# Vision block on one core: the last tile's store in two halves from two queues, and the last unit's identity products ahead of unit 6's output

## The chip, the core and the metric

The kernel runs on one core of a Trainium2 chip. A core has TensorE (matmuls, into PSUM banks), VectorE, ScalarE, GpSimd and SyncE (SP, which here only issues transfers and waits). Engines run their own instruction streams and meet through semaphores. Transfers between memory and SBUF are issued by SP and ScalarE, each on a queue of its own (q1 is SP's, q10 is ScalarE's in the profile), and are carried out by 16 DMA engines. The metric is the device time of one execution in microseconds; lower is better.

## What is computed

A patch embedding, an attention block and a second attention block with gated low-rank terms in its projection, each with a residual and a layer norm. Tokens are 32 images of 16 patches, 512 in all, with 192 features and 12 heads of 16. Both edits concern the tail: context, output projection, residual, layer norm and the store. The reference, cut to that:

```python
h = _L0_tok_ref(x, W, b, pos_emb)                 # patches @ W + b + pos_emb
h = _layernorm(h + _L0_attn_ref(h, ...))          # block 1
h = _layernorm(h + _L0_ffn_ref(h, ...))           # block 2

def _layernorm(x, axis=-1, eps=1e-05):
    m = jnp.mean(x, axis=axis, keepdims=True)
    v = jnp.var(x, axis=axis, keepdims=True)
    return (x - m) / jnp.sqrt(v + eps)

# _L0_ffn_ref, its end:
    attn = softmax(q @ k^T * SCALE)
    out = attn @ v
    return out @ Wproj.T + bproj
```

## The kernel before

512 tokens are four tiles of 128 rows (TILES = 4). A unit is one tile in one block: units 0 to 3 are block 1, units 4 to 7 are block 2 (UNITS = 8, LAST = 7). The kernel is written in engine streams, so the order of the code inside one engine's block is the order in which that engine runs; between engines only semaphores order the work.

For each unit TensorE turns h into hT, makes keys, queries and values, scores, the context (line 729), and the output projection (line 740). The function output(u) multiplies cxT (the turned context, made by VectorE on line 459) by the output weights. For units 0 to 5 VectorE adds the residual afterwards. For units 6 and 7 TensorE adds it itself: residual(u) multiplies hT by the identity (line 748) into the same PSUM bank as output(u), starting the accumulation there. output_bank gives G for unit 6 and V for unit 7. In the trace each fp32 matmul is two passes, so residual is four matmul rows and output is four.

The end of TensorE's stream (lines 790 to 797) is: values(7), context(6), residual(6), eight idle products, context(7), output(6), residual(7), output(7). output(u) waits for cxT_ok; context(7) waits for the turned probabilities and for the values of unit 7. Residual(7) waits only for queries that were made long before.

Layer norm of unit 6: ScalarE's moments(6) reads bank G (lines 353 and 356) once output(6) has signalled late_y_ps; GpSimd makes veps (line 264) and rstd by a power of -0.5 (line 267); VectorE normalizes (line 502). Layer norm of unit 7: VectorE takes bn_stats, bn_aggr and veps (lines 481, 486, 489) once output(7) has raised late_y_ps to 2; GpSimd makes rstd of unit 7 right behind that of unit 6; VectorE normalizes (line 499). VectorE's stream ends with moments(7), last_normed(6), last_normed(7); each last_normed raises last_ok by one.

SP stores each tile with one transfer of 128 rows of 768 bytes (line 209), waiting for norm_ok or last_ok, and at the end waits for out_done, 16 for each of the four stores. ScalarE's stream ends with moments(6).

Of the kernel before, what the change touches and what calls it, by code (L numbers as in the profile page):

```python
# [11 lines left out]
P = 128  # L12
# [5 lines left out]
TOKENS = IMAGES * NTOK  # L18
TILES = TOKENS // P
UNITS = 2 * TILES  # L20
LAST = UNITS - 1
# [40 lines left out]
def slot(h):  # L62

    return SLOT.index(h // GROUP) * GROUP + h % GROUP


def tower(nc, xw_d, posb_d, w1_d, w2_d, gw_d, lb_d, bias_d, bb_d, out_d):
    with ExitStack() as ctx:
        def sb(name, shape, dtype=F32):
            return ctx.enter_context(nc.sbuf_tensor(name, shape, dtype))  # L70
# [4 lines left out]
        def sem(name):  # L75
            return ctx.enter_context(nc.semaphore(name))
# [21 lines left out]
        h = sb("h", [P, UNITS + TILES, D])  # L98
# [58 lines left out]
                             "squares_ok", "first_veps_ok", "first_kxb_ok")]  # L157
        mask_ps, mask_ok, mask_in, bc_ps, last_vy_ok, last_ok, out_done = [
            sem(n) for n in ("mask_ps", "mask_ok", "mask_in", "bc_ps", "last_vy_ok", "last_ok", "out_done")]
        late_y_ps, late_kxb_ok, late_veps_ok = [sem(n) for n in ("late_y_ps", "late_kxb_ok", "late_veps_ok")]  # L160

        def embedding_bank(g):
# [8 lines left out]
        def output_bank(u):  # L171
            return {LAST: V, LAST - 1: G}.get(u, Y)

        def context_bank(u):
            return QK if u == LAST else CX
# [16 lines left out]
        @block.sync  # L192
        def _(sp):
            sp.dma_start(xw[:, 0, 0:XA], xw_d[0, :, 0:XA]).then_inc(xw_in[0], 16)
            sp.dma_start(xw[:, 2], xw_d[2]).then_inc(xw_in[2], 16)
            sp.dma_start(xw[:, 4], xw_d[4]).then_inc(xw_in[4], 16)
            sp.dma_start(w1[0:HALF, :, 0:VC], w1_d[:, :, 0:VC]).then_inc(w1qk_in, 16)
            sp.dma_start(weights[ONE:ONE + 1, 1, :], bias_d).then_inc(bias_in, 16)
            sp.dma_start(w1[0:HALF, :, VC:WC], w1_d[:, :, VC:WC]).then_inc(w1vo_in, 16)
            sp.dma_start(gw[0:HALF], gw_d).then_inc(gw_in, 16)  # L200
            sp.dma_start(weights[HALF:HALF + EXPERTS, 0, WC:WC + OC], bb_d).then_inc(bb_in, 16)
            sp.dma_start(lb[:], lb_d).then_inc(lb_in, 16)
            sp.dma_start(w2[0:HALF], w2_d).then_inc(w2_in, 16)
            for g in range(TILES):
                if g < TILES - 2:
                    sp.wait_ge(norm_ok, TILES + g)
                else:
                    sp.wait_ge(last_ok, g - TILES + 3)
                sp.dma_start(out_d[g * P:(g + 1) * P, :], h[:, UNITS + g]).then_inc(out_done, 16)
            sp.wait_ge(out_done, 16 * TILES)  # L210

        @block.gpsimd
        def _(pool):
# [75 lines left out]
        def _(act):  # L289
# [34 lines left out]
            def values(u):  # L324

                act.wait_ge(v_ps, u + 1)
                if u == 0:
                    act.wait_ge(vy_ready, PAIRS)
                if u >= 2:
                    act.wait_ge(cx_ps, u - 1)  # L330
                for m in range(PAIRS // 2 if u == LAST else 0, PAIRS):
                    last = act.activation(vy[32 * m:32 * m + 32, u % 2, :, m, 0:HD],  # L332
                                          V[32 * m:32 * m + 32, 0:D].rearrange("p (h d) -> p h d", h=HEADS), ACT.Copy)
                last.then_inc(vy_ok, 1)
# [10 lines left out]
            def moments(u):  # L345

                if u == LAST - 1:
                    act.wait_ge(late_y_ps, 1)
                    out = G[:, 0:D]
                else:  # L350
                    act.wait_ge(y_ok, u + 1)
                    out = y[:, u]
                act.activation(y_less[:, 2 * u - 2], out, ACT.Copy, scale=-1.0 / D,
                               accum_out=less_mean[:, u]).then_inc(mean_ok, 1)
                act.wait_ge(mean_ok, u)
                act.activation(y_less[:, 2 * u - 1], out, ACT.Square, bias=less_mean[:, u],  # L356
                               accum_out=squares[:, u]).then_inc(squares_ok, 1)
# [48 lines left out]
            exps(LAST)  # L406
            values(LAST)
            moments(LAST - 1)

        @block.vector  # L410
        def _(dve):
# [164 lines left out]
        def _(pe):  # L576
            def idle_products(n):
                for _ in range(n):
                    pe.matmul(T[:, 0:P], idle[:], idle[:], start=True, stop=True)  # L579
# [134 lines left out]
            def context(u):  # L714
                pe.wait_ge(pT_ok, u + 1)
                pe.wait_ge(vy_ok, u + 1)
                if u == LAST:
                    pe.wait_ge(last_vy_ok, 1)
                else:
                    pe.wait_ge(kxa_ok, u + 2)  # L720
                    if u >= 1:
                        pe.wait_ge(cx_ok, u)
                for c in range(CC):
                    for s in range(CS):
                        for a in range(CA):
                            hd = 2 * CA * c + CS * a + s
                            out = context_bank(u)[32 * a:32 * a + 32, c * CS * CXW:(c + 1) * CS * CXW]\
                                .rearrange("p (m s d) -> p m s d", m=PAIRS, s=CS)[:, :, s, :]
                            last = pe.matmul(out, probT[:, u, slot(hd)], vy[:, u % 2, hd], start=True, stop=True)  # L729
                last.then_inc(cx_ps, 1)  # L730

            def output(u):
                w = w1 if u < TILES else w2
                pe.wait_ge(cxT_ok, u + 1)
                if u == 0:
                    pe.wait_ge(emb_ok, TILES)
                elif u < LAST - 1:
                    pe.wait_ge(y_ok, u)
                for c, rows in enumerate((HALF, ONE + 1)):
                    last = pe.matmul(output_bank(u)[:, 0:D], cxT[0:rows, u, c, :], w[0:rows, c, OC:OC + D],  # L740
                                     start=(c == 0 and u < LAST - 1), stop=(c == 1), skip_group_check=True)
                last.then_inc(y_ps if u < LAST - 1 else late_y_ps, 1)

            def residual(u):

                pe.wait_ge(q_ok, UNITS)
                for c in range(2):
                    pe.matmul(output_bank(u)[:, c * HALF:(c + 1) * HALF], hT[0:HALF, u, c, :], ident[0:HALF, 0:HALF],
                              start=(c == 0), stop=False, skip_group_check=True)
# [42 lines left out]
            residual(LAST - 1)  # L792
            idle_products(8)
            context(LAST)
            output(LAST - 1)
            residual(LAST)
            output(LAST)


# [42 lines left out]
```

## Time and profile before

| | us |
|---|---|
| median of 3 runs | 64.95 |
| lowest, highest of them | 64.79, 67.97 |
| the profiled execution's own time | 65.1 |
| its span, first to last instruction | 63.2 |
| mean granted clock of TensorE | 0.975 of full speed |

| engine | busy us | share of the span | instructions |
|---|---|---|---|
| TensorE, matmul | 57.0 | 90% | 715 |
| TensorE, weight load | 49.2 | 78% | 715 |
| VectorE | 42.5 | 67% | 120 |
| ScalarE | 35.6 | 56% | 119 |
| GpSimd | 19.9 | 31% | 48 |

Times in the trace are microseconds from the first instruction. A row of a timeline is the start, the length from that start to the end of the last of the merged instructions, the engine (PE is TensorE's matmul, PEld its weight load, DVE VectorE, ACT ScalarE, POOL GpSimd, SPq and ACTq the issuing of transfers by SP and ScalarE), the line, the operation, output and input tiles with partitions and elements, the count, and in brackets the idle time before it with what ended it. Matmuls are pipelined, so a following row can start before the one before it has ended.

### The profile page before, as it was taken

Reading aid. Unit: us, or ns where it says so; the run is one execution under the profiler, and the core shown is the slowest. Engines: PE = TensorE matmul, PEld = TensorE weight load, DVE = VectorE, ACT = ScalarE, POOL = GpSimd, SP = SyncE. Lnnn points to the kernel's source line nnn. Section 1 sums busy time; section 2 is a strip of 40 time slices with the busy share of each in tenths; the row PEclk is TensorE's granted clock in tenths of the full one; section 3 lists DMA queues with packets and bytes.
Section 4 is the critical chain, followed back from the end, with each engine's and each line's share of the span. In section 5 each row is a group of like instructions: output and inputs, shape, how many; then the busy total and the mean of one; then the engine's idle time right before and its main releaser. Section 6 shows DMA issues by size and latency. Waiting matters only on the chain.

```text
span 63.2 us, 1844 instructions
## 1 busy us (share of the span) xinstructions
PE 57.0 (90%) x715; PEld 49.2 (78%) x715; DVE 42.5 (67%) x120; ACT 35.6 (56%) x119; POOL 19.9 (31%) x48
## 2 busy tenths in 40 slices
PE   3999999999999999899999999999999999998400
PEld 3999999759794895896499779977996887788200
DVE  2810000176494998998898699769986997998460
ACT  0092000324799489598599569948993982731300
POOL 5998000300006009006700850094019200430430
PEclk9999999999999999999999999999999999999955
DMA  0799999991000000000000000000000100010012
GB/s 0 199 398 410 365 320 282 282 235 28 0 0 0 0 0 10 0 0 0 0 16 0 5 0 0 10 0 0 0 0 0 61 12 0 0 44 28 0 40 84
DMA packets 2730, 4.47 MB, mean 71 GB/s; under 512 B 281, under 2 KB 1753, under 8 KB 2722
## 3 DMA queue, kind: packets, MB, share of 16 engines
q1 hardware_dynamic: 2002, 2.95, 16.1%
q10 hardware_dynamic: 720, 1.41, 6.4%
q8 instruction: 6, 0.10, 0.6%
q14 instruction: 2, 0.02, 0.1%
HBM read 3.96 MB, written 0.39 MB: 69 GB/s over the span
## 4 chain that ended last, share of the span: by engine, by line
PE 70%; DVE 10%; ACT 6%; POOL 6%; issue 3%; POOLq 1%; ACTq 0%
PE ps_qk L641 10%; PE ps_cx L630 9%; PE ps_v L655 7%; PE ps_y L740 6%; PE ps_t L579 6%; PE ps_qk L587 4%; PE ps_cx L729 4%; PE ps_cx L587 3%; POOL kxb L253 3%; PE ps_v L587 3%; PE ps_s L710 3%; PE ps_s L696 3%; PE ps_y L587 3%; PE ps_g L666 2%; PE ps_t L602 2%
## 5 line engine op out<-in xcount | busy, mean ns | idle before, releaser
L332 ACT ACTIVATE vy<-ps_v 32x192 f32<-32x192 f32 x30 | 9.8, 328 | 0.8 <-PE ps_v L655 0.4
L253 POOL TENSOR_TENSOR kxb<-k,head 64x512 f32<-64x512 f32 x6 | 6.2, 1034 | 10.9 <-ACT k L308 10.9
L264 POOL TENSOR_SCALAR veps<-squares 128x1 f32<-128x1 f32 x6 | 1.1, 190 | 23.2 <-ACT y_less L356 23.2
L641 PE MATMUL ps_qk<-hT,weights 97*128 97x128 f32 (+2 forms) x56 | 8.2, 274 | 0.0
L641 PEld LDWEIGHTS ps_qk<-hT,weights 97*128 97x128 f32 (+2 forms) x56 | 7.4, 190 | 0.0
L655 PE MATMUL ps_v<-weights,hT 97*128 97x192 f32 (+2 forms) x32 | 6.6, 329 | 0.0
L416 DVE TENSOR_TENSOR h<-ps_qk,pos 128x192 f32<-128x192 f32 x1 | 0.4, 357 | 9.0 <-PE ps_qk L587 9.0
L630 PE MATMUL ps_cx<-hT,weights 97*128 97x128 f32 (+2 forms) x32 | 5.6, 297 | 0.4 <-DVE cx L453 0.3
L420 DVE TENSOR_TENSOR kxa<-ps_cx,head 128x512 f32<-128x512 f32 x8 | 5.5, 682 | 0.6 <-PE ps_cx L630 0.6
L630 PEld LDWEIGHTS ps_cx<-hT,weights 97*128 97x128 f32 (+2 forms) x32 | 4.2, 189 | 2.2 <-issue 1.7
L655 PEld LDWEIGHTS ps_v<-weights,hT 97*128 97x128 f32 (+2 forms) x32 | 5.0, 190 | 0.2 <-issue 0.2
L439 DVE TENSOR_REDUCE top<-ps_s 128x12 f32<-128x384 f32 x8 | 4.3, 532 | 1.2 <-PE ps_s L710 1.1
L579 PE MATMUL ps_t<-idle 128*128 128x128 bf16 x39 | 4.1, 294 | 1.0 <-DVE idle L534 1.0
L740 PE MATMUL ps_y<-weights,cxT 96*128 96x192 f32 (+1 forms) x24 | 5.0, 330 | 0.0
L729 PEld LDWEIGHTS ps_cx<-vy,probT 128*32 128x32 f32 x168 | 3.5, 109 | 1.7 <-issue 1.4
L446 DVE STREAM_TRANSPOSE probT<-prob 128x384 f32<-128x384 f32 x8 | 4.6, 576 | 0.3
L729 PE MATMUL ps_cx<-vy,probT 128*32 128x68 f32 x168 | 4.7, 226 | 0.0
L441 DVE TENSOR_TENSOR sc<-ps_s,top 128x384 f32<-128x384 f32 x8 | 4.5, 558 | 0.3
L579 PEld LDWEIGHTS ps_t<-idle 128*128 128x128 bf16 x39 | 3.8, 139 | 1.0 <-DVE idle L534 1.0
L267 POOL TENSOR_TENSOR rstd<-veps,minus_half 128x1 f32<-128x1 f32 x8 | 4.4, 549 | 0.6
L338 ACT ACTIVATE prob<-sc 128x384 f32<-128x384 f32 x8 | 4.1, 519 | 0.5 <-DVE sc L441 0.4
L361 ACT ACTIVATE mask<-ps_s 128x384 f32<-128x384 f32 x1 | 0.5, 491 | 6.8 <-PE ps_s L684 6.8
(129 smaller groups left out, 134.8 us busy)
## 6 DMA issues: line engine op xcount, KB each, us to landing
xw<-in_xw ACTq DMA_DIRECT2D x3, 352.0 KB, 6.2
xw<-in_xw SPq DMA_DIRECT2D x2, 352.0 KB, 5.1
weights<-in_w SPq DMA_DIRECT2D x2, 288.0 KB, 8.0
weights<-in_w SPq DMA_DIRECT2D x1, 576.0 KB, 9.6
out<-h SPq DMA_DIRECT2D x4, 96.0 KB, 1.6
lb<-in_lb SPq DMA_DIRECT2D x1, 288.0 KB, 7.9
xw<-in_xw SPq DMA_DIRECT2D x1, 224.0 KB, 3.1
posb<-in_posb ACTq DMA_DIRECT2D x1, 192.0 KB, 8.4
```

What stands on the lines that cost most here:

```text
L253: pool.tensor_tensor(kxb[:, u], k2[:, u].unsqueeze(1).to_broadcast([DB, GROUP, P]), head4[0:DB].unsqueeze(2).to_broadcast([DB, GROUP, P]), ...
L332: last = act.activation(vy[32 * m:32 * m + 32, u % 2, :, m, 0:HD], V[32 * m:32 * m + 32, 0:D].rearrange("p (h d) -> p h d", h=HEADS), ACT. ...
L420: dve.tensor_tensor(kxa[:, u], CX[:, K1:K1 + P].unsqueeze(1).to_broadcast([P, GROUP, P]), head4[:].unsqueeze(2).to_broadcast([P, GROUP, P] ...
L441: dve.tensor_tensor(sc[:, u], scores_ps, top[:, u].unsqueeze(2).to_broadcast([P, HEADS, PAIR]), ALU.subtract).then_inc(sub_ok, 1)
L446: dve.transpose(probT[:, u].rearrange("p h q -> p (h q)"), prob[:, u].rearrange("p h k -> p (h k)")).then_inc(pT_ok, 1)
L579: pe.matmul(T[:, 0:P], idle[:], idle[:], start=True, stop=True)
L587: last = pe.matmul(embedding_bank(g)[:, 0:D], xw[:, c, x:x + P], xw[:, c, TOKENS // 2:XA], start=(c == 0), stop=(c == FC - 1))
L630: last = pe.matmul(CX[:, K1:K1 + P], w[:, KC:KC + P], a, start=(i == 0), stop=(i == len(parts) - 1))
L641: last = pe.matmul(out[:, c:c + P], w[:, c:c + P], a, start=(i == 0), stop=(i == len(parts) - 1))
L655: last = pe.matmul(V[:, 0:D], a, w[:, VC:VC + D], start=(i == 0), stop=(i == len(parts) - 1))
L729: last = pe.matmul(out, probT[:, u, slot(hd)], vy[:, u % 2, hd], start=True, stop=True)
L740: last = pe.matmul(output_bank(u)[:, 0:D], cxT[0:rows, u, c, :], w[0:rows, c, OC:OC + D], start=(c == 0 and u < LAST - 1), stop=(c == 1), ...
```

## The change

The last tile's store is split by rows: SP sends rows 0 to 63 of the tile, and ScalarE, at the end of its stream, waits for the same normalization (last_ok at 2) and sends rows 64 to 127 on its own queue with a new semaphore half_done. SP then waits for out_done as before and for half_done. The other three stores are as before. In TensorE's stream residual(LAST) moves ahead of output(LAST - 1).

```diff
+        half_done = sem("half_done")
...
@@ sync
-                sp.dma_start(out_d[g * P:(g + 1) * P, :], h[:, UNITS + g]).then_inc(out_done, 16)
+
+                n = P // 2 if g == TILES - 1 else P
+                sp.dma_start(out_d[g * P:g * P + n, :], h[0:n, UNITS + g]).then_inc(out_done, 16)
             sp.wait_ge(out_done, 16 * TILES)
+            sp.wait_ge(half_done, 16)
@@ scalar
             values(LAST)
             moments(LAST - 1)
+            act.wait_ge(last_ok, 2)
+            act.dma_start(out_d[TOKENS - P // 2:TOKENS, :], h[P // 2:P, UNITS + TILES - 1]).then_inc(half_done, 16)
@@ tensor
             idle_products(8)
             context(LAST)
+            residual(LAST)
             output(LAST - 1)
-            residual(LAST)
             output(LAST)
```

TensorE's stream at its end, before: context(7) into bank qk, then output(6) into bank g, residual(7) and output(7) into bank v.

```order
181 L748 MATMUL ps_g<-ident,hT 128x96 x2
182 L579 MATMUL ps_t<-idle 128x128 x8
183 L729 MATMUL ps_qk<-vy,probT 32x4x17 x12
184 L740 MATMUL ps_g<-weights,cxT 128x192 x2
185 L748 MATMUL ps_v<-ident,hT 128x96 x2
186 L740 MATMUL ps_v<-weights,cxT 128x192 x2
187 L68 UNCONDITIONAL_BRANCH
```

And with the change (its lines are numbered six higher here: 754 is residual, 746 output):

```order
181 L754 MATMUL ps_g<-ident,hT 128x96 x2
182 L585 MATMUL ps_t<-idle 128x128 x8
183 L735 MATMUL ps_qk<-vy,probT 32x4x17 x12
184 L754 MATMUL ps_v<-ident,hT 128x96 x2
185 L746 MATMUL ps_g<-weights,cxT 128x192 x2
186 L746 MATMUL ps_v<-weights,cxT 128x192 x2
187 L68 UNCONDITIONAL_BRANCH
```

The two identity products into bank v have moved up by one place, between context(7) and output(6).

ScalarE's stream at its end with the change; before, its rows are the same without the DMA:

```order
83 L342 ACTIVATE prob<-sc 128x384
84 L336 ACTIVATE vy<-ps_v 32x12x16 x2
85 L357 ACTIVATE y_less,less_mean<-ps_g 128x192
86 L360 ACTIVATE y_less,squares<-ps_g,less_mean 128x192
87 L414 DMA out<-h 64x192
88 L68 UNCONDITIONAL_BRANCH
```

One transfer of 64 rows now stands between ScalarE's last moment and the end of its program.

## Rows read from the trace of the kernel before

**Rows 1.** Chain that ended last, from 56.7 us: start, length, what.

```profile
56.72 0.45 DVE cxT L459
...
57.21 0.93 PE ps_g L740 x4
...
58.62 0.42 ACT y_less L356
...
59.49 0.55 POOL rstd L267
...
60.70 0.48 DVE h L499
```

**Rows 2.** Timeline of TensorE (matmuls, weight loads), 54.5 us to its end.

```profile
54.51 0.68 PE L729 MATMUL ps_cx<-vy,probT 128*32 128x68 f32 x24
55.12 0.52 PEld L748 LDWEIGHTS ps_g<-ident,hT 96*128 96x128 f32 x4
...
55.53 0.55 PEld L579 LDWEIGHTS ps_t<-idle 128*128 128x128 bf16 x8
...
56.18 0.68 PE L729 MATMUL ps_qk<-vy,probT 128*32 128x68 f32 x24
...
57.21 0.92 PE L740 MATMUL ps_g<-weights,cxT 96*128 96x192 f32 x4 [0.35 <-DVE cxT L459]
...
57.97 0.58 PE L748 MATMUL ps_v<-ident,hT 96*128 96x96 f32 x4
...
58.39 0.84 PE L740 MATMUL ps_v<-weights,cxT 96*128 96x192 f32 x4
```

**Rows 3.** Timeline of VectorE and GpSimd, from 57.7 us.

```profile
57.79 0.44 DVE L459 STREAM_TRANSPOSE cxT<-cx 96x256 f32<-96x256 f32 x1
...
59.22 0.19 POOL L264 TENSOR_SCALAR veps<-squares 128x1 f32<-128x1 f32 x1 [3.42 <-ACT y_less L356]
59.27 0.37 DVE L481 BATCH_NORM_STATS2 st<-ps_v 128x6 f32<-128x192 f32 x1 [1.04 <-PE ps_v L740]
...
59.88 0.15 DVE L489 TENSOR_SCALAR veps<-mv 128x1 f32<-128x1 f32 x1
...
60.12 0.55 POOL L267 TENSOR_TENSOR rstd<-veps,minus_half 128x1 f32<-128x1 f32 x1
```

**Rows 4.** The last issue on SP, and landing of all four stores of line 209.

```profile
61.21 0.33 SPq L209 DMA_DIRECT2D out<-h  x1
...
DMA to landing us min/median/max: 1.6/1.6/2.5
```

**Rows 5.** SP's waits: engine, line, releaser, total us, times, longest.

```profile
SPq L68 <- DMA out<-h: 1.3, 1, 1.3
...
SPq L68 <- PEq L68: 0.2, 1, 0.2
```

**Rows 6.** Windows: length, busy of five engines, granted clock, DMA share, GB/s.

```profile
58.20:59.30 1.10, 1.03 (x8) 0.73 (x6) 0.06 (x2) 0.90 (x4) 0.08 (x1) 1.00 0.00 0
...
61.86:62.00 0.14, 0.00 (x0) 0.00 (x0) 0.00 (x0) 0.00 (x0) 0.00 (x0) 0.50 0.00 0
62.00:62.46 0.46, 0.00 (x0) 0.00 (x0) 0.00 (x0) 0.00 (x0) 0.00 (x0) 0.50 0.64 214
```

**Rows 7.** First issues; DMA queues' packets from 0.79 to 2.00 and 2.20 us.

```profile
0.79 0.39 SPq L194 DMA_DIRECT2D xw<-in_xw  x1
...
0.79 0.40 ACTq L290 DMA_DIRECT2D xw<-in_xw  x1
...
q1 hardware_dynamic: 15, 0.03, 16.5%
...
q10 hardware_dynamic: 5, 0.01, 1.0%
```

**Rows 8.** DMA queues and issues from 49.4 to 52.5 us, kind, packets, MB, share.

```profile
q8 instruction: 1, 0.02, 2.6%
...
out<-h SPq DMA_DIRECT2D x1, 96.0 KB, 2.5
```

## The prediction

> **What bounds the kernel now.** I read the page first. TensorE is busy 57.0 of 63.2 us, so the body of the kernel is matmul bound, but both edits touch only what follows 56.8 us. So the rest is read there. The chain of waits from 56.7 us on [rows 1] shows which path sets the end: VectorE turns unit 6's context (to 57.17), TensorE makes unit 6's output (57.21 to 58.14), ScalarE takes its two moments (to about 59.1), GpSimd takes veps (from 59.22) and rstd of unit 6 (59.49 to 60.04), then rstd of unit 7, VectorE normalizes unit 7 (60.70 to 61.18), and the last transfer leaves. I then read the timeline of TensorE [rows 2], and of VectorE and GpSimd [rows 3], because unit 7's own path has almost no slack: its cxT is ready at 57.79 + 0.44 = 58.23, its output ends at 58.39 + 0.84 = 59.23, its bn_stats start at 59.27 and its veps are ready at 59.88 + 0.15 = 60.03. Unit 6's rstd ends at 59.49 + 0.55 = 60.04. So the two paths meet on GpSimd within 0.01 us, and rstd of unit 7 starts at 60.12. An earlier unit 7 is worth nothing unless the 0.08 from there is the wait for veps; a later unit 6 costs nearly all of its delay.
>
> After the last VectorE instruction come 2.0 us of the span: SP issues the last transfer at 61.21 for 0.33 [rows 4], waits 1.3 for it, and 0.2 for the other engines [rows 5]. In the windows of the DMA engines [rows 6] the data of this transfer moves only from 62.00 to 62.46; it starts 0.8 after the issue began, and SP goes on at 61.54 + 1.3 = 62.84, which is 0.38 after the data. So the 1.6 from issue to landing are 0.8 before the first packet, 0.46 of data, and some 0.35 to 0.38 behind it.
>
> **The change part by part.**
>
> *The identity products of unit 7 (residual) go ahead of unit 6's output.* Four matmuls (two in fp32, each of two passes in the trace) move; none is added. Their place now: unit 7's context starts at 56.18. Unit 6 shows the spacing [rows 2]: context at 54.51, residual at 55.12, so 0.61 later; the next weight load (an idle product) starts 55.53 - 55.12 = 0.41 after that. So residual of unit 7 would start at 56.18 + 0.61 = 56.79, and its place for the next weight load is free at 57.20. Unit 6's output can't start before 57.21, when its cxT is there. The gap of 0.35 in which TensorE waited there is just filled. The cost for unit 6 is 0 by this count; the upper end is one pass of residual, 0.10 (57.97 to 58.55 holds four starts, the last pass takes 0.275, so (0.58 - 0.275) / 3 = 0.10), if the weight load of output queues behind the last pass.
>
> For unit 7, output now starts when its cxT is ready. Unit 6's output shows that: cxT to 57.17 [rows 1], start at 57.21 (0.04 later), end 0.92 later. So 58.23 + 0.04 + 0.92 = 59.19 in place of 59.23. The gain is 0.04. The residual's four passes (some 0.41) are thus taken off TensorE's stretch ahead of unit 7's output, but all but 0.04 of them lay under the wait for cxT, whose VectorE instructions don't move. GpSimd's meeting point gives on all of this 0.04 or nothing: between 0 and -0.04, and I take -0.04, since 60.12 is as far from veps (0.09) as unit 6's rstd start is from its own veps (59.49 against 59.22 + 0.19 = 59.41, so 0.08). If unit 6 is delayed by 0.10, rstd of unit 7 can move by at most that: +0.10.
>
> No PSUM bank changes: residual still writes the V bank behind unit 7's context, which waits for the last readers of V. TensorE's granted clock is still 1.00 from 58.20 to 59.30 [rows 6], which is its full level, 2.4 GHz, and the gap of 0.35 gives way to one of about 0.13 behind output of unit 6 (58.14 to 58.27), so I cost the clock at nothing.
>
> *The last tile leaves in two halves of 64 rows.* SP issues rows 0 to 63 and ScalarE rows 64 to 127, both when the last normalization is done at 61.18. ScalarE has nothing behind this wait but the end of the program, and its work ends at about 59.1. So its new wait holds nobody until the barrier; its issue, some 0.33 to 0.40, ends by 61.6, hidden by the landing at 62.8. SP waits for two semaphores now, one more instruction: 0.03, an estimate from the time that SP took to answer the last normalization (61.18 to 61.21).
>
> What do the halves save? The trace has no 64-row store, so I bound it. Work of the DMA engines: 0.64 of 0.46 us is 0.29 per engine [rows 6], about eight packets each, and both halves spread over the same 16 engines, so 0.29 stays. At best the issue scales with the rows (0.33 / 2 saves 0.17) and the rest of the data stretch, 0.46 - 0.29 = 0.17, in which engines start one after another, vanishes: -0.34, and with the extra wait -0.31. At worst the two queues disturb each other as they do at the start of the kernel [rows 7]: SP and ScalarE both issue at 0.79, for 0.39 and 0.40 in place of 0.33 (+0.07), and until 2.00 us only q1 (SP's queue) has moved packets, q10 (ScalarE's) none; it has 5 by 2.20. The second queue is up to 0.2 late, together with the wait +0.30. The ends are nearly symmetric. I take -0.02: the start of the kernel is the only row with both queues at once, but each half there was a full 128 rows and every queue was cold.
>
> By the Trainium skill, "DMA: Bandwidth & Descriptors", section "Rules for kernel authors", two transfers of disjoint partition halves serialize, because both use the same 16 engines, and one 128-partition transfer is better; what is saved is the issuing time of the sequencer. This would keep the data term at 0 and leave at most the halved issue. The same page (section on the anatomy of one DMA) puts most of a fixed 2 us into the receipt behind the last byte; here only 0.38 of 1.6 us lie behind the data, so the measurement decides.
>
> *Sum.* Against the profiled execution's own 65.1 us (span 63.2, and 1.9 around it): -0.04 - 0.02 = -0.06, so 65.04. The profiled execution stands 0.15 above the median of the runs, 64.95. So the forecast for the median is 64.89, or **64.9 us**.
>
> **The rivals.**
>
> 1. *The forecast: nothing that a measurement sees*, within 0.2 of 64.9. For it: the meeting on GpSimd [rows 3], the gap that cxT leaves anyway [rows 2], and the shared engines [rows 6]. Chance 0.62.
>
> 2. *The halves land clearly earlier.* The 0.8 before the first packet is the longest part of the landing; if it grows with the number of rows, both queues work on it at once. With the lower bound above and the 0.04 of TensorE: 64.95 - 0.31 - 0.04 = 64.6. Against it: 0.5 of the 0.8 lie behind the issue instruction, and nothing shows that they scale. Chance 0.17.
>
> 3. *The second queue is late* (slower). SP's half lands as before, ScalarE's 0.2 to 0.3 later, as its first packets do at the start [rows 7]; SP ends on half_done. 64.95 + 0.30 - 0.04 = 65.2. It decides the time from the point where ScalarE's half lands behind SP's. Against it: q1 and q10 carry 64 rows each, and no other traffic is there. Chance 0.13. This is the likeliest way to the other side.
>
> 4. *The order on TensorE delays unit 6's output* by 0.10, with the halves at -0.02: 65.0. It would be seen as output of unit 6 starting after 57.3. Chance 0.04 by itself as the larger effect.
>
> 5. *A straggler.* The first store of the kernel landed after 2.5 us in place of 1.6 [rows 8]: the stretch from its issue on holds an instruction packet of another queue (q8), a 16 engines' share of 2.6%. If an instruction packet hits one of the halves, 0.9 is added: 65.85. For it: one more instruction on ScalarE and one on SP could call for it; against it: minimum and median of the four stores are 1.6 [rows 4]. Chance 0.04.
>
> **How the numbers follow.** 2% is 1.3 us, about what a measurement of this kernel can tell from no change. No case reaches it on either side: the whole stretch from the last issue to landing is 1.6 us and the two ends of my bounds are -0.35 (-0.31 - 0.04) and +0.40 (0.30 + 0.10). Faster by over 2%: 0.02. Slower by over 2%: 0.02, a straggler together with a late queue. Within 2%: 0.96. For the range I take rivals 2 and 3 in: from 64.6 to 65.2, and since single runs of before lie between 64.79 and 64.95 except one at 67.97, I put the upper end at 65.3. The straggler and half of rival 4's tail are left out, less than 0.2 together.
>
> **What would show it.** Residual of unit 7 starts at 56.8 and TensorE is idle for some 0.13 just ahead of unit 7's output, which starts at 58.27,, while output of unit 6 still starts at 57.21; a start past 57.3 is rival 4. Output of unit 7 ends at 59.19, rstd of unit 7 starts at 60.08, the last normalization at 60.66. If rstd stays at 60.12, GpSimd keeps the gain. Of the transfer: both issues at about 61.2, the landing of each 1.5 to 1.7 later, data in a stretch of about 0.46. A data stretch of 0.3 and landings of 1.3 are rival 2; q10's packets starting 0.2 behind q1's are rival 3. The prediction is wrong if SP's last wait is below 1.1 or above 1.6, or if the chain no longer ends through GpSimd.

## The result: slower by about one per cent, and the profile after

| | us | ratio to before |
|---|---|---|
| forecast | 64.9 (64.6 to 65.3) | |
| the change, first timing, 4 runs | 66.09 (65.41 to 66.87) | 1.0138 [1.0080, 1.0196] |
| before, beside it, 4 runs | 65.09 (64.79 to 67.97) | |
| the change, timed again, 12 runs | 65.89 (65.18 to 66.47) | 1.0087 [1.0041, 1.0133] |
| before, beside that, 23 runs | 65.34 (64.73 to 66.31) | |

By the ratios the change is slower, by 0.9 us in the first timing and by 0.6 us in the longer one. The ratios leave out executions in the chip's slower state, which the medians keep, so the two differ a little. The cost is within 2% as forecast, but the time is outside the forecast's range, and on the side to which the third and the fifth rival pointed (the fourth too, with 65.0, by less than a measurement sees). The profiled execution took 65.8 us, its span 63.9 in place of 63.2.

The timeline of the changed kernel from 56.2 us on (start, length, engine, line, operation, in brackets the idle time before and what ended it) answers to [rows 2], [rows 3] and [rows 4]:

```profile
56.27 0.67 PE L735 MATMUL ps_qk<-vy,probT 128*32 128x68 f32 x24
...
56.81 0.44 DVE L465 STREAM_TRANSPOSE cxT<-cx 96x256 f32<-96x256 f32 x1
...
56.88 0.69 PE L754 MATMUL ps_v<-ident,hT 96*128 96x96 f32 x4
...
57.40 0.84 PE L746 MATMUL ps_g<-weights,cxT 96*128 96x192 f32 x4
...
57.88 0.44 DVE L465 STREAM_TRANSPOSE cxT<-cx 96x256 f32<-96x256 f32 x1
...
58.38 0.92 PE L746 MATMUL ps_v<-weights,cxT 96*128 96x192 f32 x4
...
60.77 0.48 DVE L505 TENSOR_SCALAR h<-ps_v,mv,rstd 128x192 f32<-128x192 f32 x1
61.28 0.57 ACTq L414 DMA_DIRECT2D out<-h  x1
```

Everything here starts 0.09 later than before (56.27 against 56.18 for unit 7's context); that is from the embedding, not from the change, and I come back to it. Counted from the start of unit 7's context, the output of unit 6 ends at (57.40 + 0.84) - 56.27 = 1.97, before at 1.95, and the output of unit 7 at (58.38 + 0.92) - 56.27 = 3.03, before at 3.05. The last normalization ends at (60.77 + 0.48) - 56.27 = 4.98 against 5.00. So TensorE's part did what was forecast for it, at a smaller size. The granted clock is 1.00, the full level of 2.4 GHz, from 56.27 to 59.30.

The rest is in the transfer. SP's last issue in a window of its own, then the DMA issues of the two halves (KB each, us from issue to landing), then SP's waits (total, times, longest):

```profile
61.28 0.53 SPq L212 DMA_DIRECT2D out<-h  x1
```

```profile
out<-h SPq DMA_DIRECT2D x1, 48.0 KB, 1.9
out<-h ACTq DMA_DIRECT2D x1, 48.0 KB, 2.2
```

```profile
SPq L214 <- DMA out<-h: 1.7, 1, 1.7
...
SPq L68 <- PEq L68: 0.2, 1, 0.2
```

The halves take 0.53 and 0.57 to issue, where the whole tile took 0.33 [rows 4], and land after 1.9 and 2.2 in place of 1.6. From the last normalization to the end the trace has 2.68 us, before 2.04: 0.64 more, and 0.09 from the start and -0.02 from TensorE make up the 0.7 of the span.

The DMA queues' packets in two windows, 61.9 to 62.7 us and then 62.72 to 63.2 us, show when the data moves. In the first only SP's q1 has packets; all of q10's are in the second:

```profile
q1 hardware_dynamic: 61, 0.04, 21.4%
...
q10 hardware_dynamic: 80, 0.05, 40.4%
```

The half's packets run from 62.46 to 62.84 on q1 (SP's) and from 62.73 to 63.12 on q10, so SP's first one comes 1.19 us after its issue began and ScalarE's 1.45 us. Before, data began 0.8 after the issue [rows 6].

### The profile page after: what moved, and what is told of

Same layout as the page of the kernel before. It is cut to its first block, busy times and chain, and to the rows that moved or that the text cites. A ratio compares the mean times of both kernels' runs of the same rounds, so it can differ in the third digit from the quotient of the medians.

```text
span 63.9 us, 1846 instructions
## 1 busy us (share of the span) xinstructions
PE 57.3 (90%) x715; PEld 49.3 (77%) x715; DVE 42.5 (67%) x120; ACT 35.5 (56%) x119; POOL 19.9 (31%) x48
## 4 chain that ended last, share of the span: by engine, by line
PE 75%; ACT 6%; POOL 6%; DVE 4%; issue 3%; POOLq 1%
PE ps_qk L647 9%; PE ps_cx L636 9%; PE ps_v L661 8%; PE ps_t L585 6%; PE ps_y L746 5%; PE ps_cx L735 5%; PE ps_qk L593 4%; PE ps_cx L593 3%; POOL kxb L257 3%; PE ps_v L593 3%; PE ps_s L716 3%; PE ps_s L702 3%; PE ps_y L593 3%; PE ps_g L672 2%; PE ps_t L608 2%
```

## The experiments

I had two theories at the start: A, the two queues issuing at one moment cost the time; B, the order on TensorE delays unit 6. The first four runs share one chip and the runs of before (median 65.39 of 29).

**The order of TensorE alone.**

```diff
             context(LAST)
+            residual(LAST)
             output(LAST - 1)
-            residual(LAST)
             output(LAST)
```

> Only the identity products of unit 7 move ahead of unit 6's output; the last store stays one transfer of 128 rows on SP. Theory A (the two queues cost the time): the tail up to the last normalization takes what it took before or 0.04 us less, so the time is that of before, -0.04 to +0.02 us (ratio 0.999 to 1.000), and the store lands 1.6 after its issue. Rival B (the order on TensorE costs it, by a later output of unit 6): unit 6's output starts 0.1 or more later behind the start of unit 7's context than 1.03, and the kernel is 0.1 us slower or more.

Measured: ratio 1.0054 [1.0005, 1.0103]. The timeline, though, is that of the change, and the store takes what it took before:

```profile
56.86 0.67 PE L729 MATMUL ps_qk<-vy,probT 128*32 128x68 f32 x24
...
57.98 0.84 PE L740 MATMUL ps_g<-weights,cxT 96*128 96x192 f32 x4
...
58.96 0.92 PE L740 MATMUL ps_v<-weights,cxT 96*128 96x192 f32 x4
...
61.35 0.48 DVE L499 TENSOR_SCALAR h<-ps_v,mv,rstd 128x192 f32<-128x192 f32 x1
```

The last normalization ends 61.83 - 56.86 = 4.97 after the start of unit 7's context (before 5.00), and 2.04 from there to the end as before. The tail is 0.03 us shorter, while the ratio says 0.35 longer, and the expectation of 1.000 at most was missed. Unit 7's context itself starts 0.68 us later than before, and nothing ahead of it was edited. Hence a second timing of the same kernel, with the whole change beside it:

> The order of TensorE alone again (the kernel of the first experiment, unchanged), to see whether its 1.0054 [1.0005, 1.0103] stands, although its trace from the start of unit 7's context to the end is 0.03 us shorter than before. If the order costs something that the tail doesn't show, the ratio is again 1.004 or more; if the first ratio was spread of the early part, it lies within 0.997 to 1.003.

Measured: 1.0011 [0.9962, 1.0061]. Theory B falls. The first ratio was spread: in the embedding, the third and fourth pair of matmul passes of that profile run longer than in the changed kernel's. These two pairs, with the order alone and then with the change:

```profile
5.71 0.85 PE L587 MATMUL ps_v<-xw 128*128 128x192 f32 x2
6.35 0.74 PE L587 MATMUL ps_y<-xw 128*128 128x192 f32 x2
```

```profile
5.70 0.49 PE L593 MATMUL ps_v<-xw 128*128 128x192 f32 x2
6.02 0.49 PE L593 MATMUL ps_y<-xw 128*128 128x192 f32 x2
```

From the fifth pair (6.93 here, 6.34 in the change) to unit 7's context both take 49.93 us. This stretch ahead moves single executions by half a microsecond and more. The traces show two things in it. The first is TensorE's granted clock: its record of full clock (2.4 GHz) begins at 5.50 us before, at 5.67 in the change, at 6.85 with the order alone and between 3.72 and 7.07 in all fifteen profiles, and pairs that start ahead of it follow each other after 0.64, pairs behind it after 0.32 to 0.33, as with half the clock. (The windows view shows 1.00 there because the record has no entry ahead of it.) TensorE had been at work without a gap since 1.04 before the clock rose. The second is a load: in four profiles the fifth pair waits 0.37 to 1.34 us for xw, where ScalarE's first whole xw load landed at 6.35 to 7.25 in place of 5.67 to 5.95. Why the clock rises earlier in one execution than in another, and why the load lands late in some, stays open.

**The whole change again.**

> The whole change again, on the same chip as the order alone, with more rounds than at first. From the tail of the traces it costs 0.61 us, so a ratio of 1.009 to 1.010 against before; at first it was 1.0138 [1.008, 1.0196]. If it is again at 1.013 or more, something beyond the tail adds 0.2 to 0.3 us.

Measured: 1.0087 [1.0041, 1.0133], that is 0.57 us, with 0.61 from the tail. The ratio expected was 1.009 to 1.010, and the interval holds both. So nothing beyond the tail is needed to account for the change.

**The halves alone.** The store as in the change, TensorE as before.

> Only the store is split over SP and ScalarE; TensorE's order is that of before. Theory A: the issues take 0.53 to 0.57 in place of 0.33, ScalarE's half lands 2.2 after its issue, SP's 1.9, and the kernel is 0.6 to 0.7 us slower (ratio about 1.010). Rival B: under 0.3 us slower.

Measured: 1.0123 [1.0075, 1.0171]; landings 1.9 and 2.2, 2.66 from the last normalization to the end. The tail's whole cost, 0.62, is in the store. This run doesn't tell which part of it.

**Both halves on SP.**

```diff
-                sp.dma_start(out_d[g * P:(g + 1) * P, :], h[:, UNITS + g]).then_inc(out_done, 16)
-            sp.wait_ge(out_done, 16 * TILES)
+                n = P // 2 if g == TILES - 1 else P
+                for r in range(0, P, n):
+                    sp.dma_start(out_d[g * P + r:g * P + r + n, :], h[r:r + n, UNITS + g]).then_inc(out_done, 16)
+            sp.wait_ge(out_done, 16 * (TILES + 1))
```

> The last tile leaves in two halves of 64 rows, both from SP, one behind the other; TensorE's order is that of before. If two queues issuing at one moment are what costs (A1), each issue takes 0.33 again, the second starts 0.33 to 0.37 after the first and lands 1.4 to 1.6 after that, so the kernel is 0.2 to 0.37 us slower. If a transfer of 64 rows is itself slower than one of 128 (A2), both issues take over 0.5, and the kernel is 0.8 us slower or more.

Measured: 1.0128 [1.0062, 1.0194], 2.98 from the last normalization to the end. SP's two issues, each in a window of its own:

```profile
60.80 0.54 SPq L211 DMA_DIRECT2D out<-h  x1
...
61.38 0.60 SPq L211 DMA_DIRECT2D out<-h  x1
```

The first issue has no other beside it and still takes 0.54. So a second queue isn't what makes the issue long.

**The whole tile on ScalarE's queue.**

```diff
-                sp.dma_start(out_d[g * P:(g + 1) * P, :], h[:, UNITS + g]).then_inc(out_done, 16)
+                if g < TILES - 1:
+                    sp.dma_start(out_d[g * P:(g + 1) * P, :], h[:, UNITS + g]).then_inc(out_done, 16)
...
             moments(LAST - 1)
+            act.wait_ge(last_ok, 2)
+            act.dma_start(out_d[TOKENS - P:TOKENS, :], h[:, UNITS + TILES - 1]).then_inc(out_done, 16)
```

> The whole last tile leaves in one transfer of 128 rows from ScalarE's queue, with SP waiting for it; TensorE's order is that of before. If ScalarE's queue is slow or cold by itself (A3), its issue takes over 0.5 or its landing over 2.0, and the kernel is 0.4 us slower or more. If only the two issues at one moment cost (A1), the issue takes 0.33 to 0.40 and lands after 1.6 to 1.7, and the kernel is within 0.1 us of before.

Measured: issue 0.35, landing 1.7, ratio 1.0052 [1.0000, 1.0104], 2.14 from the last normalization to the end. That is 0.10 more than before: 0.04 from the landing, and 0.06 behind it, where SP here too has two waits in a row (last_ok, then out_done). The ratio stands for 0.34 us, but its interval reaches down to the 0.10. ScalarE's queue is neither slow nor cold to speak of.

```profile
62.64 0.35 ACTq L411 DMA_DIRECT2D out<-h  x1
```

So it must be the size. A new theory, C: only a store of 128 rows is issued on a short path. I tested it with single stores by SP in the middle of the kernel, where SP has nothing to do.

**Probe of shapes, 13 single stores.**

```diff
+            sp.wait_ge(emb_ok, 1)
+            sp.wait_ge(w2_in, 16)
+            for i, (n, m) in enumerate([(128, 192), (64, 192), (128, 192), (64, 192), (112, 192), (96, 192), (48, 192),
+                                        (32, 192), (16, 192), (8, 192), (1, 192), (128, 96), (64, 96)]):
+                sp.dma_start(out_d[0:n, 0:m], h[0:n, 0, 0:m]).then_inc(probe_done, 16)
+                sp.wait_ge(probe_done, 16 * (i + 1))
             for g in range(TILES):
```

> The kernel of before, with 13 more stores from SP in the stretch from about 15 us on where SP has nothing to do, each waited for before the next is issued: rows by columns 128x192, 64x192, 128x192, 64x192, 112x192, 96x192, 48x192, 32x192, 16x192, 8x192, 1x192, 128x96, 64x96. They store embedding rows into the first tile of the output, which the kernel's own store overwrites at the end. Theory C (a store of 128 rows is issued on a shorter path than any other row count): 0.33 for 128x192 and 128x96, 0.5 or more for every other, also for 112 and for 1 row, and a landing 0.3 longer for 64 rows than for 128. Rival D (the issue grows or falls with the number of rows): issues run steadily with the rows, so 112 rows are within 0.05 of 128, and 1 row is far from 64. Rival A1 (only simultaneous issues cost, and the two issues of 0.54 and 0.60 from SP alone had another cause): 64 rows alone take 0.33.

SP's timeline, one window for each store; in order 64, 128, 64, 112, 96, 48, 32 and 1 rows, then 128 and 64 rows of 96 columns:

```profile
16.91 0.53 SPq L208 DMA_DIRECT2D out<-h  x1
...
18.96 0.34 SPq L208 DMA_DIRECT2D out<-h  x1
...
20.61 0.49 SPq L208 DMA_DIRECT2D out<-h  x1
...
22.51 0.33 SPq L208 DMA_DIRECT2D out<-h  x1
...
24.27 0.33 SPq L208 DMA_DIRECT2D out<-h  x1
...
26.68 0.31 SPq L208 DMA_DIRECT2D out<-h  x1
...
28.18 0.32 SPq L208 DMA_DIRECT2D out<-h  x1
...
32.27 0.23 SPq L208 DMA_DIRECT2D out<-h  x1
...
33.36 0.36 SPq L208 DMA_DIRECT2D out<-h  x1
...
35.02 0.47 SPq L208 DMA_DIRECT2D out<-h  x1
```

Each store waits for the one before, so the distance of two starts is a landing and some 0.02: 128 rows take 20.61 - 18.96 = 1.65, 64 rows 22.51 - 20.61 = 1.90, 48 rows 28.18 - 26.68 = 1.50. Both theory C and its rivals missed. The issue hardly changes with the rows, except that it takes 0.5 for 64 of them: 112, 96, 48 and 32 rows are as quick as 128. A store of 64 rows lands later than one of 128, with half the data. The store of 96 rows took 2.4 (26.68 - 24.27) with a short issue, and a packet of the instruction queue ran beside it; this is the fifth rival's straggler, hitting a probe. The DMA queues from 24.2 to 27 us:

```profile
q8 instruction: 1, 0.02, 2.1%
```

**A finer probe.** The same, with other row counts, first rows and widths.

> The probe of 13 single stores again, in SP's free stretch, with other shapes: rows 0-127, 64-127, 0-63, 0-79, 80-127 (48 rows), 0-55, 0-59, 0-62, 0-64, 0-71, then rows 0-63 with 48 columns, rows 96-127 (32 rows), rows 32-95 (64 rows). Theory E (exactly 64 rows is the slow shape, whatever the width and the first row): 0.47 to 0.53 for the four transfers of 64 rows, 0.31 to 0.34 for 128, 80, 72, 56, 48 and 32 rows. Rival F (a band around 64 rows is slow): 56 to 80 rows all 0.45 or more. For 60, 63 and 65 rows E says 0.31 to 0.34 as well. If the upper half (64-127) lands 0.3 later than the lower one, the lateness of ScalarE's half in the changed kernel lies in its rows; if both land 1.9 to 2.0 after the issue, it lies in the second queue.

The same windows, in order: rows 64 to 127; 0 to 63; 80 rows; 56 rows; 65 rows; 64 rows of 48 columns; rows 96 to 127 (32); rows 32 to 95 (64):

```profile
16.71 0.53 SPq L208 DMA_DIRECT2D out<-h  x1
...
19.21 0.49 SPq L208 DMA_DIRECT2D out<-h  x1
...
21.10 0.34 SPq L208 DMA_DIRECT2D out<-h  x1
...
24.20 0.33 SPq L208 DMA_DIRECT2D out<-h  x1
...
30.30 0.31 SPq L208 DMA_DIRECT2D out<-h  x1
...
33.80 0.47 SPq L208 DMA_DIRECT2D out<-h  x1
...
35.54 0.32 SPq L208 DMA_DIRECT2D out<-h  x1
...
37.97 0.55 SPq L208 DMA_DIRECT2D out<-h  x1
```

Theory E holds: all stores of exactly 64 rows take 0.47 to 0.55 (0.53 was expected at most), at every first row and width tried; 65, 60 (0.33), 63 (0.28), 72 (0.30) and all other counts tried take 0.37 or less, the 0.37 for 128 rows. The first packet of a 64-row store comes 1.13 to 1.21 after its issue began, of the others 0.71 to 0.87. Whether the upper half by itself lands later than the lower this run doesn't settle: an instruction packet fell into its landing. The row halves with a later issue, further down, settle it.

**One half only.** Rows 64 to 127 of the last tile are left out.

> Only rows 0 to 63 of the last tile are stored, by SP; rows 64 to 127 are left out. TensorE's order is that of before. Theory C: the issue takes 0.53 and the landing comes 1.85 to 1.95 after it, so half the work ends 0.25 to 0.3 us later than the whole of before. Theory A1: issue 0.33 or less, landing 1.3 to 1.6, faster than before.

Measured: 1.0142 [1.0075, 1.0208]; issue 0.53, landing 1.9, and 2.34 from the last normalization to the end, 0.30 more than for the whole tile. Half the work on one queue is slower than all of it. The ratio stands for 0.9 us, far more than these 0.30; it rests on 4 runs, and the profile has another 0.27 us ahead of unit 7's context. I have not timed it again, so the 0.30 goes by the trace alone.

**Column halves.** The same two queues, 128 rows each.

```diff
-                n = P // 2 if g == TILES - 1 else P
-                sp.dma_start(out_d[g * P:g * P + n, :], h[0:n, UNITS + g]).then_inc(out_done, 16)
+                n = D // 2 if g == TILES - 1 else D
+                sp.dma_start(out_d[g * P:(g + 1) * P, 0:n], h[:, UNITS + g, 0:n]).then_inc(out_done, 16)
...
-            act.dma_start(out_d[TOKENS - P // 2:TOKENS, :], h[P // 2:P, UNITS + TILES - 1]).then_inc(half_done, 16)
+            act.dma_start(out_d[TOKENS - P:TOKENS, D // 2:D], h[:, UNITS + TILES - 1, D // 2:D]).then_inc(half_done, 16)
```

> The last tile is split over SP and ScalarE as in the change, but by columns: each transfer has all 128 rows and 96 of the 192 columns; TensorE's order is that of before. Theory C (the row count decides): both issues take 0.33 to 0.40 and land 1.6 to 1.8 after, so the kernel is within 0.25 us of before. Theory A1 (two queues at one moment cost): issues of 0.53 and more, landings of 1.9 and 2.2 as with row halves, 0.6 us slower.

```profile
out<-h SPq DMA_DIRECT2D x1, 48.0 KB, 1.5
out<-h ACTq DMA_DIRECT2D x1, 48.0 KB, 1.7
```

Issues of 0.33 and 0.37, 2.17 from the last normalization to the end. Against the row halves (2.66) that is 0.5 less with the same bytes, queues and moment. The ratio to before is 1.0067 [1.0020, 1.0114], so 0.43 us where 0.25 at most was expected; the tail is only 0.13 longer. The other 0.3 would have to be the spread ahead of the tail, as with the order alone, but this kernel was not timed a second time, so that is not shown.

**Uneven row halves**, 96 rows from SP and 32 from ScalarE.

```diff
-                n = P // 2 if g == TILES - 1 else P
+                n = 96 if g == TILES - 1 else P
...
-            act.dma_start(out_d[TOKENS - P // 2:TOKENS, :], h[P // 2:P, UNITS + TILES - 1]).then_inc(half_done, 16)
+            act.dma_start(out_d[TOKENS - 32:TOKENS, :], h[96:P, UNITS + TILES - 1]).then_inc(half_done, 16)
```

> The last tile over both queues again, but 96 rows from SP and 32 from ScalarE; TensorE's order is that of before. Theory E: issues 0.33 and 0.31 to 0.40, no landing later than 1.75 after the last normalization, so 2.05 to 2.2 from it to the end, against 2.66 in the change and 2.04 before; the time is 0 to 0.15 us above before. Theory A1 (any two transfers issued at one moment from two queues cost 0.6): 2.6 to the end.

```profile
out<-h SPq DMA_DIRECT2D x1, 72.0 KB, 1.7
out<-h ACTq DMA_DIRECT2D x1, 24.0 KB, 1.8
```

Ratio 1.0018 [0.9970, 1.0065]; issues 0.33 and 0.38, 2.34 to the end. Theory E's figure of 2.05 to 2.2 was missed by 0.14: the 32 rows, which take 1.43 alone (29.61 - 28.18 in the first probe), land after 1.8 here. The 1.43 is from SP's queue, but a change of queue cost 128 rows only 0.04. The second queue at the same moment does cost something of its own.

**Row halves, ScalarE's issue 0.4 later.**

```diff
             act.wait_ge(last_ok, 2)
+            act.activation(y_less[:, 0], y[:, 0], ACT.Copy).then_inc(late_issue, 1)
+            act.wait_ge(late_issue, 1)
```

> Row halves of 64 as in the change, but ScalarE copies a tile between its wait and its issue (about 0.4 later); TensorE's order is that of before. If the two 64-row issues slow each other, SP's takes less than 0.53 and ScalarE's lands 1.9 after its own issue in place of 2.19. Theory E: both still take 0.5 or more, and SP's half still lands 1.9 after its issue; the end comes 2.66 + 0.4 less at most 0.3.

```profile
out<-h SPq DMA_DIRECT2D x1, 48.0 KB, 1.9
out<-h ACTq DMA_DIRECT2D x1, 48.0 KB, 1.9
```

Both issues take 0.53, ScalarE's half lands 1.92 after its own issue in place of 2.19, and the end comes at 2.80, in one profiled execution. So the extra 0.27 of ScalarE's half in the change comes from issuing at one moment with SP, and the 0.3 of each half doesn't. It also shows that the upper 64 rows are no slower than the lower: both halves land after 1.92 here.

**One semaphore for both halves**, with SP waiting once.

```diff
-            sp.wait_ge(out_done, 16 * TILES)
-            sp.wait_ge(half_done, 16)
+            sp.wait_ge(out_done, 16 * (TILES + 1))
...
-            act.dma_start(out_d[TOKENS - P // 2:TOKENS, :], h[P // 2:P, UNITS + TILES - 1]).then_inc(half_done, 16)
+            act.dma_start(out_d[TOKENS - P // 2:TOKENS, :], h[P // 2:P, UNITS + TILES - 1]).then_inc(out_done, 16)
```

> Row halves on SP and ScalarE as in the change, but both count on one semaphore, and SP waits once; TensorE's order is that of before. The second wait is held to cost 0.06 (63.49 to 63.55 in the changed kernel): the stretch from the last normalization to the end is 2.66 with two semaphores, and 2.60 here. If the second wait is free, 2.66.

Measured: 2.63 to the end, and from the last landing to the end 0.40 in place of 0.46. The second wait costs 0.06: every kernel here with one wait at SP's end takes 0.39 to 0.40 from the last landing to the end, every one with two in a row 0.46. The landing was 0.02 later by itself. The ratio, 1.0123 [1.0041, 1.0204], can't resolve this.

No version beat before. Moving the identity products alone is worth 0.03 us in the trace, which no timing here can show, and every split of the last store that I ran ends later than the single store of 128 rows.

## Why the prediction was wrong, step by step

Tail from the last normalization to the end, us: before 2.04, one half of 64 rows alone 2.34, row halves with one semaphore 2.63, row halves 2.66, column halves 2.17, uneven halves 2.34. The 0.62 to 0.64 of the halves (the second figure in the changed kernel itself) are 0.30 for the 64-row shape, 0.27 for two queues at one moment, and 0.06 for the second wait.

- *The residual costs unit 6 nothing* (0, upper end 0.10): nearly right, 0.02. The four passes were issued where forecast (0.61 behind the context), but the first weight load of output started 0.07 after its cxT (57.32 against 57.25) in place of 0.04. Its first matmul row starts 1.13 behind the context in place of 1.03 (57.40 - 56.27, 57.21 - 56.18), which I had called the sign of rival 4, but its end moved by 0.02 only. Unit 7's output gained 0.02 in place of 0.04.
- *GpSimd's meeting point* (all or nothing): rstd of unit 7 started 0.02 earlier counted from the context, so it had waited for veps. The last normalization followed, -0.02. Rival 4 is out: with the order alone the tail is 0.03 shorter.
- *ScalarE's wait holds nobody*: right. *The extra wait of SP*, 0.03: it was 0.06.
- *What the halves save*, -0.02 between -0.31 and +0.30: this step failed. It came out at +0.64, and SP's last wait at 1.7, above the 1.6 that I had given as the sign of being wrong. The sum of its upper end took 0.33 for the issue of any store and added at most 0.07 for company. The actual issue of 64 rows is 0.53 alone, its data starts 1.19 after the issue in place of 0.84, and it lands 0.30 later with no second queue at all. I had bounded an unmeasured shape by scaling the measured one down, with "at best the issue scales with the rows" and no bound that a smaller transfer could be dearer by itself. With that bound, +0.3 more, the range would have reached 65.5, and the third rival would have been likelier.
- *Rival 3, the second queue is late*: its mechanism is real and was of the forecast size, 0.27 against 0.2 to 0.3. By itself it would have given its 65.2. It decided the end as it said, with ScalarE's half landing behind SP's. I gave it 0.13, since each queue carries only 64 rows and no other traffic is there, and since the one row with both queues was from the cold start of the kernel. None of this was a reason to doubt it: 60 us later the delay is the same.
- *Rival 2, earlier halves*: its mechanism, a stretch ahead of the data that grows with the rows, is hardly there: in the probes the first packet comes after 0.84 with 128 rows, 0.82 with 32 and 0.71 with one, and after 1.2 with 64. SP's column half landed after 1.5 in place of 1.6, but the same shape by itself took 35.02 - 33.36 = 1.66 in the probe, so even that gain is not secure.
- *Rival 5, a straggler*: no instruction packet met the last store in the change.
- *The rule of the Trainium skill* ("DMA: Bandwidth & Descriptors", "Rules for kernel authors", two transfers of disjoint partition halves don't pay): the runs agree with its advice, not to split. Its reason, that both halves share the 16 engines, can't be the whole of the 0.6: one half alone already costs 0.30, and the issuing time, which it counts as saved, grew. Whether the sharing makes the 0.27 is not separated here: the two queues' packets overlap for only 0.1 us (q1 to 62.84, q10 from 62.73). The prediction's other sentence on this page of the Trainium skill (its section on the anatomy of one DMA) compares unlike things: that section describes transfers issued by GpSimd, and these are issued by SP.
- The clock, and the PSUM banks: nothing seen in the tail, as forecast (granted clock 1.00 to the end of TensorE's work).

The medians add one more. I started from 64.95, the median of three runs of before; it is 65.09 of the four beside the first timing and 65.34 of the 23 beside the second, which is above my upper end of 65.3 with no change at all. So of the 66.09 - 64.89 = 1.20 between forecast and first timing 0.14 is this base, and 0.67 is the stretch from unit 7's context to the end (+0.61 in place of -0.06). The other 0.4 stands in no stretch of the tail, and the longer timing doesn't repeat it. And my range of 0.7 us was to hold a median whose single runs spread over 1.3 us (65.18 to 66.47 in the second timing). The profiles have that spread ahead of the tail: the fifth pair of passes starts anywhere from 5.81 to 7.29.

## What to carry to other kernels

A smaller transfer isn't always a cheaper one: price a new shape by a probe on an idle queue before splitting a store that sets the end, and allow it to be dearer. In this kernel the last store was best as one transfer of full height on one queue; a second queue at the same moment brought its own delay (0.27 us for 64 rows, some 0.4 for 32), and a second wait 0.06. Where medians spread by more than the effect, compare stretches of the trace from one event to another.

## What the runs showed of the hardware

- A store of exactly 64 rows takes 0.47 to 0.55 us to issue alone from SP and 0.53 from ScalarE (up to 0.57 at one moment with another, 0.60 right behind another), against 0.23 to 0.38 for 1, 8, 16, 32, 48, 56, 60, 63, 65, 72, 80, 96, 112 and 128 rows. Its first packet comes 1.13 to 1.21 after the issue began in place of 0.71 to 0.87. This holds for all widths (48, 96, 192 columns) and first rows (0, 32, 64) tried. Why this count is slow stays open; loads weren't tried.
- Two issues at one moment from SP and ScalarE delay the one from ScalarE: its landing grew from 1.92 to 2.19 for 64 rows, and to 1.85 for 32 rows, which took 1.43 alone from SP. Whether the issuing or the shared DMA engines hold it stays open.
- One instruction packet beside a store makes it land late: after 2.4 with one of 16 KB (96 rows), in place of about 1.6. In all fifteen profiles the first of the kernel's own four stores has such a packet beside it and lands after 2.1 to 2.7, and SP's later whole-tile stores, whose data no such packet meets, land after 1.6.
- Two waits in a row at SP's end take 0.06 more than one.
